# Graph layer with neighbour maximum: another order on VectorE, and the adjacency tile in four transfers

## The edit

VectorE's order in a step becomes: slot 1's mask of tile t-3 (`second_picks`), the words of tile t-2, then the first chunk's maximum of tile t-3. The signal `words_read` stays behind all three. The adjacency tile is loaded with four transfers of 128 x 512 (2 KB a row) in place of one of 128 x 2048 (8 KB a row); all four signal `adj_in`, and `signs` waits for all.

```diff
+PARTS = 4
...
                 done(sp, sign_done, now.t, 1)
-                sp.dma_start(adj_sb[:], adj_rows[bass.ds(now.t * P, P), :]).then_inc(adj_in, 16)
+                for at in range(0, N, N // PARTS):
+                    sp.dma_start(adj_sb[:, at:at + N // PARTS],
+                                 adj_rows[bass.ds(now.t * P, P), at:at + N // PARTS]).then_inc(adj_in, 16)
...
                 if three:
-                    first_chunk(three)
+                    second_picks(three)
                 if two:
                     done(dve, words_sum, two.t)
                     top_words(two, 0)
                     both = top_words(two, 1)
                 if three:
-                    second_picks(three)
+                    first_chunk(three)
                 if two:
                     after(both)
                     dve.sem_inc(words_read, 1)
...
             def signs(now):
                 r = now.p % (2 * U)
-                act.wait_ge(adj_in, 16 * (now.t + 1))
+                act.wait_ge(adj_in, 16 * PARTS * (now.t + 1))
```

## What the kernel has to compute

```python
mask = A != 0
scores = where(mask, -arange(N), -inf)
vals, idx = top_k(scores, 25)              # the 25 neighbours of lowest number
feats = where(vals > -inf, X[idx], -inf)
agg = feats.max(axis=2)
agg = where(degree <= 25, maximum(agg, 0), agg)
out = relu(concat([X, agg]) @ W + b)
x = layernorm(X + out)                     # no scale or shift, eps 1e-5
```

## Baseline

| | before |
|---|---|
| median of three runs | 2464.09 us |
| the profiled execution: its time, its span | 2470.3 us, 2468.7 us |
| PE busy | 2011.7 us (81%) |
| VectorE (DVE) busy | 1906.8 us (77%) |
| GpSimd (POOL) busy | 1701.6 us (69%) |
| ScalarE (ACT) busy | 1521.7 us (62%) |
| mean granted TensorE clock | 0.914 |
| DMA | 146526 packets, 304.44 MB, mean 123 GB/s |
| chain that ended last | POOL 32%, issue 23%, DMA 21%, DVE 18%, PE 4% |

### Its profile

One profiled execution on the slowest core, in us unless ns is written; L12 is line 12 of the kernel. 1 busy time (PEld: TensorE's weight loads), 2 busy tenths in 40 slices (PEclk: granted clock), 3 DMA queues, 4 the chain that ended last, 5 costly groups with the idle time before them and its releaser, 6 DMA issues.

```text
span 2468.7 us, 49499 instructions
## 1 busy us (share of the span) xinstructions
PE 2011.7 (81%) x17928; PEld 1812.1 (73%) x17928; DVE 1906.8 (77%) x4346; ACT 1521.7 (62%) x1810; POOL 1701.6 (69%) x1594
## 2 busy tenths in 40 slices
PE   5788888888888878887888877988888888888862
PEld 4677877777777777776777777877877777777751
DVE  4767767877788877886778877888778887788865
ACT  5566666666666666665666656666666666666620
POOL 6565666777767776776667777677776777667744
PEclk8889999999998999999989999998999999999985
DMA  4233333443433343343344344343343433434322
GB/s 158 92 115 119 109 128 119 122 138 123 139 124 125 120 141 126 121 140 123 112 131 139 118 126 139 119 146 125 120 138 124 137 126 122 146 105 132 104 78 65
DMA packets 146526, 304.44 MB, mean 123 GB/s; under 512 B 41519, under 2 KB 99684, under 8 KB 129015
## 3 DMA queue, kind: packets, MB, share of 16 engines
q1 hardware_dynamic: 73264, 185.23, 21.8%
q0 software_dynamic: 72960, 115.52, 16.7%
HBM read 371.85 MB, written 17.83 MB: 158 GB/s over the span
## 4 chain that ended last, share of the span: by engine, by line
POOL 32%; issue 23%; DMA 21%; DVE 18%; PE 4%; POOLq 2%; ACT 0%; DVEq 0%; SPq 0%; ACTq 0%
POOL rows L397 28%; DMA rows<-in_x_dram,idx 21%; DVE rows L626 4%; DVE ps_pick L613 4%; POOL list_rows L504 3%; DVE most L602 3%; PE ps_pick L1060 1%; POOL xp L387 1%; PE ps_y L1088 1%; DVE most_in L825 1%; DVE idx L827 1%; DVE absent L823 1%; DVE scale L661 1%; DVE n_rest L601 0%; PE ps_y L1106 0%
## 5 line engine op out<-in xcount | busy, mean ns | idle before, releaser
L397 POOL DMA_INDIRECT rows<-in_x_dram,idx x1280 | 1371.4, 1071 | 607.7 <-issue 363.8
L1060 PE MATMUL ps_pick<-xp,pick 128*128 128x256 f32 x8192 | 1086.3, 287 | 56.7 <-DVE rows L626 52.7
L1060 PEld LDWEIGHTS ps_pick<-xp,pick 128*128 128x128 f32 x8192 | 1008.8, 192 | 66.5 <-issue 58.1
L872 ACT CAST mask<-ps_work 128x1024 f16<-128x1024 bf16 x256 | 256.7, 1003 | 350.4 <-PE ps_work L1006 347.7
L894 ACT ACTIVATE rows<-zeros 128x2560 f32<-128x2560 f32 x128 | 299.5, 2340 | 219.1 <-DVE agg L641 218.9
L882 ACT ACTIVATE code<-ps_work 128x512 bf16<-128x512 f32 x512 | 278.5, 594 | 194.3 <-PE ps_work L1020 193.9
L1006 PE MATMUL ps_work<-ident_h,sign_sb 128*128 128x128 bf16 x2048 | 172.1, 233 | 265.0 <-DVEq L802 256.9
L613 DVE TENSOR_TENSOR ps_pick<-ps_pick,rows 128x1024 f32<-128x1024 f32 (+1 forms) x256 | 244.9, 957 | 163.5 <-PE ps_pick L1060 88.0
L620 DVE TENSOR_TENSOR rows<-ps_pick,rows 128x1024 f32<-128x1024 f32 x128 | 156.2, 1220 | 277.2 <-DMA rows<-in_x_dram,idx 269.4
L1006 PEld LDWEIGHTS ps_work<-ident_h,sign_sb 128*128 128x128 bf16 x2048 | 133.4, 104 | 282.8 <-issue 281.4
L1088 PE MATMUL ps_y<-w_sb,hT 128*128 128x256 f32 x1024 | 323.3, 473 | 0.0
(11 more groups left out here) (132 smaller groups left out, 2693.8 us busy)
## 6 DMA issues: line engine op xcount, KB each, us to landing
adj_sb<-in_adj_dram SPq DMA_DIRECT2D x128, 1024.0 KB
rows<-in_x_dram,idx POOLq DMA_INDIRECT x1280, 2.5
x_sb<-in_x_dram SPq DMA_DIRECT2D x128, 128.0 KB
out_dram<-res SPq DMA_DIRECT2D x128, 128.0 KB
x_piece<-in_x_dram SPq DMA_DIRECT2D x56, 256.0 KB
list_rows<-in_x_dram,list_idx POOLq DMA_INDIRECT x200, 2.9
list_rows<-in_x_dram SPq DMA_DIRECT2D x1, 2048.0 KB, 10.5
w_sb<-in_L_gnn_W_dram SPq DMA_DIRECT2D x1, 512.0 KB, 11.3
```

Source lines behind the costliest of these rows:

```text
L397: pool.indirect_dma_start(out=rows[:, b, k, :], out_offset=None, in_=x_rows, in_offset=bass.IndirectOffsetOnAxis(ap=idx[:, b, k:k + 1], ax ...
L872: act.copy(mask[:, 8 * h:8 * h + 8, :], ps_mask[h]).then_inc(mask_done[h], 1)
L1060: last = pe.matmul(ps_pick[c % 2][:, o, :], pick[q][:, k, :], xp[:, three.half, k, part, :], start=(k == blocks[0] and part == 0), stop=(k ...
```

## Timing with the edit

The edit saved 4.1% of the run time.

The changed kernel took 2360.37 us, median of four runs (2355.45 to 2367.07), against 2463.03 us for the kernel before (2453.75 to 2464.90): ratio 0.9592, 95% interval 0.9558 to 0.9627. That is 103 us, or 4.1%, less.

What follows compares the result with a forecast made beforehand. It took the ring of GpSimd's gathers, VectorE's wait for rows and the next tile's indices as the bound. From 2464 us it took 74 for the order and 10 for the split: 2380 us, range 2325 to 2445.

Steps and rivals of the forecast that it cites:

- The ring that sets the pace: GpSimd issues ten gathers, VectorE waits for rows (269.4 us), then makes the next indices, for which GpSimd waits (239.1 us).
- 2.47 us of words and mask: VectorE's work between first maximum and chunk 1's meeting, claimed to run while VectorE would wait anyway: about 2.47 us.
- not all comes back: At chunk 1's meeting, rows of gathers 5 to 8 are needed, so it moves up by only 0.98 us.
- 0.98 us in 75 steps, 74 us: The new order's claimed gain: chunk 1's meeting 0.98 us earlier in some 75 steps, 74 us.
- the landing time: Gather 8's end to chunk 1's meeting, 3.95 us in one step, applied to the step before: 1204.94 to 1208.89.
- the sign of the split: Four adj transfers with 2 KB rows should let gathered rows in sooner: a gain, taken as 10 us.
- the new wait for the words: VectorE waiting for the words' sums, which end about 1.1 us after the previous tile's last maximum.
- the slow side: Strongest opposite case: saved time goes into waiting for gathers 5 to 8, words add 58 us, 2522 us; slower 0.08.

## Afterwards

### Why the prediction was right, and where its sum was off

**The measured cause.** VectorE's new order alone took the kernel to 2340.76 us, ratio 0.9483; the four transfers alone left it at 1.0016; both together gave 0.9592. So the order is the whole gain and the split a loss beside it (the kernel before had 2467.13 us beside the first two and 2463.03 us beside the last). The ring that sets the pace runs from a tile's ten gathers over the meeting of chunk 1 to the next tile's indices, and back to GpSimd. The new order shortened its link from first gather to meeting from 14.05 to 12.91 us; the links behind it stayed (3.26 to 3.23 us, 1.07 to 1.21 us). The ring's 1.02 us less in some 126 steps are 129 us, and 126 were measured. What went is the time for which the rows of gathers 5 to 8 lay ready while VectorE was still at words and mask: 1.18 us a step before, 0.12 us with the new order. From the first gather to the landing of these rows it took 12.87 us before and 12.80 us after.

**Right: what bounds the kernel.** The prediction named this ring, with VectorE waiting for rows and GpSimd for indices. Those two waits fell from 269.4 to 125.9 us and from 239.1 to 132.8 us.

**Right: what moves, and what then limits it.** It said that 2.47 us of words and mask leave the ring, but that not all comes back because the meeting needs the rows of gathers 5 to 8. In the changed kernel the meeting waited for them 118 times, 175.9 us.

**Off: the size of that term.** It took 0.98 us in 75 steps, 74 us, for the order; 126 us were measured. The step that failed is the landing time: 3.95 us from the end of gather 8 to the meeting, read in one step and carried over to the step before it, whose meeting began at 1209.87. The two steps are not alike. Of each stretch, the lines give busy times, granted clock, DMA share and GB/s; the first follows the load in the step whose meeting began at 1209.87, the second holds the load in the step of the 3.95 us.

```profile
1203.70:1207.30 3.60, 0.00 (x0) 0.00 (x0) 1.12 (x1) 0.00 (x0) 2.75 (x3) 0.87 0.27 76
...
1221.50:1225.80 4.30, 4.19 (x57) 3.99 (x54) 4.27 (x14) 3.53 (x3) 3.38 (x4) 1.00 0.87 321
```

In the step of the 3.95 us the load of the adjacency tile lay on gathers 6 to 8, which ended at 1224.52, and the meeting waited. In the other the load's last packet ended at 1202.77, before gather 8, and the last arrival for gathers 5 to 8 came at 1207.27, 2.33 us after gather 8's end. The rows lay ready for 2.60 us, so all of the 2.47 us could come out of that step, and not 0.98. The same holds over the run. In the 72 of 122 steps of the kernel before in which the next load's first packet came less than 6 us after the first gather, gather 8's rows landed 1.79 us after its end and the meeting stood 1.83 us behind them; in the other 50 these were 3.34 and 0.24 us. An estimate from these arrivals, with every landing left where it was and at most 2.47 us taken from a step, gives 1.04 us a step and 127 us in all, nearly all of it in the 72 steps. A wait for rows shows only the late landings, and the sum took one of these for all.

**What it did not see: where the load falls.** The new order signals `words_read` earlier in the ring; TensorE's wait for it fell from 256.9 to 139.1 us, `signs`, with which ScalarE reads the adjacency tile out of its one buffer, is done earlier, and the next load may begin 2.8 us after a tile's first gather where it was 4.4 us. Its first packet came 6 us or more after the first gather in 9 of 122 steps, where it had been 50. The rows then land 1.69 us after gather 8 in place of 2.43, but the eight gathers take 11.11 us in place of 10.44, so little of the gain is seen to come from it. That the place can cost as much is shown: with the order kept and the load held back by some 3.6 us, to 6.4 us after the first gather, the rows landed 2.78 us after gather 8, the meeting's wait for rows rose from 175.6 to 332.9 us and the kernel took 2452.01 us, ratio 0.9949. So the gain stands only while the big load stays off gathers 5 to 8. By the Trainium skill (Trainium Kernel Development and Optimization, Key Constraints), transfers issued from SyncE and from GpSimd run on the same 16 DMA engines and interleave; the trace agrees, as a load moved on SyncE, with the smaller transfers behind it, moved the landing of GpSimd's gathers from 1.69 to 2.78 us.

**Wrong: the sign of the split.** Rows of 2 KB were to let gathered rows in sooner, worth 10 us. Beside the new order they cost: 0.9592 against 0.9483, 1.1 points or some 27 us (20 us between the two medians as they stand). The queue of the direct loads took 4.58 us of each DMA engine per tile against 4.18, and gather 8's rows, where they were awaited, came 1.98 us after its end in place of 1.79. Eight transfers gave 0.9597, with gather 4's rows, where awaited, sooner (4.18 us after its end against 5.02 with four) but the meeting's wait at 262.0 us against 175.9. So the hoped-for effect is seen with eight transfers, on the rows that have slack. Four transfers of 32 whole rows took 6.14 us per engine and tile, and the kernel 2449.82 us. The Trainium skill (DMA: Bandwidth & Descriptors, Rules for kernel authors) asks for 128 partitions and at least 1 MiB in a transfer for the most bandwidth; the runs agree in order, with one transfer of 1 MB at 4.18 us against 4.58 and 6.14.

**Didn't come: the new wait for the words.** The prediction feared 1.1 us in 53 steps, 58 us on the slow side. The 1.1 us, from the last maximum of a tile to the end of the next words' sums, was again that of one step; the mean in the kernel before was 0.2 us. VectorE waited 17.0 us for the words' sums in the changed kernel, because slot 1's mask now stands first and fills the gap: with the mask put back behind the first maximum the wait was 68.3 us and the kernel 2375.6 us (ratio 0.9629, 0.9611 to 0.9648, which overlaps the whole change's).

The two misses had opposite signs, 52 us too little for the order and 10 us of gain where 27 were lost, so that 2380 us lay near 2360.37 us in part by luck.

Open: why the eight gathers took 0.67 us longer with the new order, why four transfers of 2 KB rows cost as much as eight of 1 KB, and how much of the held-back load's price belongs to SyncE's other transfers behind it.

### What to carry to other kernels

When an in-order engine waits for gathered rows, put ahead of the wait the work that needs none of them, and begin with the part whose inputs are ready earliest. To size the gain, read when the rows landed in every step, also where nobody waited: a wait shows only the late landings. A landing time read beside a large load holds the price of that collision: find where in the ring the load begins and which wait it hits, and ask where it will begin after the change. Keep a bulk load in one wide transfer, and time its start before changing its shape.

### What was not expected of the hardware

- One load of 1 MB, and the smaller transfers behind it on SyncE, moved by some 3.6 us within a step of 17.4 us changed the kernel by 111 us (2340.76 to 2452.01 us), with the same bytes and the same work on every engine.
- The same megabyte in rows of the same 8 KB took 6.14 us of each DMA engine per tile as four transfers of 32 rows and 4.18 us as one of 128 rows (the queue's other transfers included in both).
- Rows of a quarter of the length had no measurable cost with the old order (1.0016) and 1.1 points with the new one.
